# TensorE makes products that nobody reads in its waits, in a four-layer graph kernel

**Profiler page.** How to read it: one execution, slowest core, us unless ns; L and a number is a source line. 1 busy time by engine, 2 the same in 40 slices (tenths; PEclk the granted TensorE clock), 3 DMA queues, 4 the chain that set the end, 5 groups by cost and what they waited for, 6 DMA issues and landing times.

```text
span 889.6 us, 23524 instructions
## 1 busy us (share of the span) xinstructions
PE 810.4 (91%) x6360; PEld 670.2 (75%) x6360; DVE 712.3 (80%) x3093; ACT 728.6 (82%) x1793; POOL 499.7 (56%) x1129
## 2 busy tenths in 40 slices
PE   3457899999999999999999999999999999998753
PEld 2235678888888888888888888888888888776542
DVE  4544689999999999999999999999999999865541
ACT  1133789999999999999999999999999999887642
POOL 3223666766666666666666666666666665444311
PEclk9577999999999999999999999999999999998885
DMA  4332232321223223333222222222332222000000
GB/s 112 92 87 73 72 73 72 79 76 61 79 68 75 62 74 73 79 79 78 67 79 79 63 78 71 70 67 73 73 73 80 79 67 60 8 8 7 7 6 12
DMA packets 91922, 57.63 MB, mean 65 GB/s; under 512 B 10897, under 2 KB 87697, under 8 KB 91793
## 3 DMA queue, kind: packets, MB, share of 16 engines
q1 hardware_dynamic: 90016, 55.29, 23.7%
q10 hardware_dynamic: 1776, 0.85, 0.4%
HBM read 39.07 MB, written 16.78 MB: 63 GB/s over the span
## 4 chain that ended last, share of the span: by engine, by line
PE 84%; issue 4%; DMA 3%; DVE 3%; POOL 2%; ACT 2%; SPq 2%; POOLq 0%; ACTq 0%; DVEq 0%
PE small L1154 13%; PE small L1387 12%; PE small L1413 9%; PE small L1349 6%; PE s_ps L1259 6%; PE small L1337 6%; PE st_ps L1289 6%; PE o_ps L1304 6%; PE st_ps L1287 6%; PE small L1363 4%; PE small L1236 3%; PE small L1326 2%; PE small L1246 1%; DMA ks<-scratch_dram 1%; DMA bqkv_c<-in_L_gnn_bqkv_dram 1%
## 5 line engine op out<-in xcount | busy, mean ns | idle before, releaser
L942 DVE CUSTOM_DVE_ANT_0 masked<-s_ps,pen 128x256 bf16<-128x256 f32 x512 | 189.6, 412 | 21.4 <-PE s_ps L1259 21.2
L656 ACT ACTIVATE pT<-st_ps 128x512 f32<-128x512 f32 x256 | 153.8, 603 | 18.8 <-PE st_ps L1289 18.7
L1387 PE MATMUL small<-hT_rel,hTa 128*128 128x256 f32 x512 | 133.2, 394 | 0.1
L1047 DVE COPY_PREDICATED u_rel<-rel_is,small 128x512 f32<-128x512 uint16 x128 | 93.6, 731 | 21.3 <-PE small L1387 20.8
L1259 PE MATMUL s_ps<-ks,qs 96*128 96x256 bf16 x512 | 95.9, 281 | 14.4 <-DMA ks<-scratch_dram 12.8
L1387 PEld LDWEIGHTS small<-hT_rel,hTa 128*128 128x128 f32 x512 | 92.0, 195 | 12.2 <-DVE u_rel L1047 0.5
L1289 PE MATMUL st_ps<-qs,ks 98*128 98x256 bf16 x512 | 99.2, 275 | 0.0
L1287 PE MATMUL st_ps<-pen,identb 128*128 128x512 bf16 x256 | 98.2, 384 | 0.0
L419 POOL TENSOR_SCALAR vareps_ln<-moments_ln 128x2 f32<-128x2 f32 x64 | 12.4, 194 | 131.8 <-DVE moments_ln L898 131.8
L1289 PEld LDWEIGHTS st_ps<-qs,ks 98*128 98x128 bf16 x512 | 50.8, 99 | 34.7 <-issue 1.3
L1023 DVE CUSTOM_DVE_ANT_0 e_gat<-u_gat,pen 128x256 f32<-128x256 f32 x128 | 60.8, 512 | 16.7 <-ACT u_gat L722 14.0
(11 more groups left out here) (158 smaller groups left out, 2240.3 us busy)
## 6 DMA issues: line engine op xcount, KB each, us to landing
scratch_dram<-parts SPq DMA_DIRECT2D x32, 384.0 KB, 2.4
qs<-scratch_dram SPq DMA_DIRECT2D x192, 64.0 KB, 2.9
ks<-scratch_dram SPq DMA_DIRECT2D x192, 64.0 KB, 3.0
adj_i<-in_adj_dram SPq DMA_DIRECT2D x32, 256.0 KB, 2.8
x<-in_x_dram SPq DMA_DIRECT2D x32, 128.0 KB, 2.4
out_dram<-x SPq DMA_DIRECT2D x32, 128.0 KB, 1.9
hid<-in_L_gnn_W_dram ACTq DMA_DIRECT2D x2, 256.0 KB, 6.4
qs<-mT SPq DMA_DIRECT2D x32, 8.0 KB
```

What stands on the lines that cost most here:

```text
L656: act.activation(pT[:, n % R_PT], st_ps[:, s % 2], ACT.Exp, scale=QK_SCALE).then_inc(exp_done, 1)
L942: ins = dve.tensor_tensor_reduce(masked[:, t, i], s_ps[:, t, i], pen0[:, g.place(R_PEN0), t], -1.0, -LOWEST, ALU.add, ALU.min, mx[:, g.pla ...
L1387: ins = pe.matmul(bank(use)[:, t * N:(t + 1) * N], hTa[:, r, t * P:(t + 1) * P], hT_t["rel"][:, g.place(2)], start=True, stop=True)
```

**Old kernel.**

- time, median of 3: 888.8 us (887.8 to 889.31)
- profiled execution: 891.38 us, span 889.6 us
- granted clock, mean: 0.952
- TensorE busy: 810.4 us, 91%
- ScalarE, VectorE, GpSimd busy: 728.6, 712.3, 499.7 us
- DMA: 57.63 MB, mean 65 GB/s

**Task.**

```python
h = jnp.maximum(_layernorm(x), 0.0); x = x + L0(h, adj)   # 8-head attention + FFN, mask adj|adj.T|I
h = jnp.maximum(_layernorm(x), 0.0); x = x + L1(h, adj)   # graph attention
h = jnp.maximum(_layernorm(x), 0.0); x = x + L2(h, adj)   # four relations, score chosen by adj 1..4
h = jnp.maximum(_layernorm(x), 0.0); x = x + L3(h, adj)   # graph attention, then elu
return x
```

**Change tried.** Three places of TensorE's program get products of the bf16 identity with itself, 128x512 each, whose result nobody reads: 28 before the wait for the first loads; 10 in the first score chunk of graphs 0 to 3, behind the wait for the previous chunk's maximum (moved ahead) and before the wait for the stacks; and 6 ahead of the wait for the normed rows, for the first layer norm of graph 1 and for the third and fourth layer's of graphs 29, 30 and 31. They are written to PSUM banks that the next real product overwrites.

```diff
+            def keep_busy(dst, n):
+
+                for _ in range(n):
+                    pe.matmul(dst.rearrange("p (a n) -> p a n", n=P), identb[:],
+                              identb[:].rearrange("p (o n) -> p o n", o=1).broadcast_to([P, 512 // P, P]),
+                              start=True, stop=True, skip_group_check=True)
+
             pe.wait_ge(ident_ready, 2)
+            keep_busy(s_ps[:, 0].rearrange("p a n -> p (a n)"), 28)
             pe.wait_ge(first_loaded, 16 * FIRST_LOADS)
...
                 else:
+                    if (name == "front" and g.k == 1) or (name in ("rel", "gat3") and g.k > B - 4):
+                        keep_busy(bank(use)[:], 6)
                     pe.wait_ge(y_done[name], g.done(2))
...
-                if s == 0:
-                    pe.wait_ge(stack_loaded[vs], g.done(16 * 2 * SLOTS, R_STACK))
                 if g.has(1) or s > 1:
                     pe.wait_ge(s_max_done, g.part(8, s - 1))
+                if s == 0:
+                    if not g.has(4):
+                        keep_busy(s_ps[:, 0].rearrange("p a n -> p (a n)"), 10)
+                    pe.wait_ge(stack_loaded[vs], g.done(16 * 2 * SLOTS, R_STACK))
```

**After the run.** New time over old: 0.9957, so close to no change.

| | before | after |
|---|---|---|
| time, median of 5 runs each | 888.37 us (887.4 to 889.31) | 884.36 us (883.05 to 887.18) |
| ratio, 95% interval | | 0.9957 (0.9941 to 0.9973) |
| profiled execution, span | 891.38, 889.6 us | 884.61, 882.8 us |
| granted clock, mean | 0.952 | 0.973 |
| TensorE busy | 810.4 us | 825.8 us |

The change gains 3.8 us by the ratio. The two profiled executions differ by 6.8 us; that of before was 3.0 us over the median of its kernel, so the pair must not be taken as the gain. A second series with 11 runs after and 18 before gave medians of 885.9 against 887.8 us, 1.9 us apart; by its ratio, 0.9970 (0.9954 to 0.9985), the gain is 2.7 us.

What follows compares the result with a forecast made beforehand. TensorE was taken as busy without a gap at full clock while the pipeline is full, so only filling and draining could gain: 888.8 - 2.5 - 2.5 = 883.8 us, stated as 884 us, range 877.5 to 889.5.

Steps and rivals of the forecast that it cites:

- The start: Before the first loads: 28 products end near 10 us and take 1.5 us off, of which late weights hide most.
- The first graph: Filling, first graph: ten products behind six more reach past the loads' 31.17 us, warm work only pays that back: 0.
- The second graph: Filling, wait ahead of the second graph's score chunks: ten products fit into it and should give 2 us.
- The third graph: Filling, third graph's wait: ten products finish 2.8 us before the loads, the clock may have fallen again: 1 us gained.
- The fourth graph: Filling, fourth graph: nothing waited, so ten products lose 2.2 us, about half of it absorbed by small waits.
- the filling: Filling of the pipeline, start and first four graphs together: about 2.5 us gained.
- The drain: Draining of the pipeline: six products in each wait, cold runs may halve, overruns set against that: 2.5 us net gain.
- Cold runs of 4 to 8 us: Drain, 833 to 841 and 855 to 862 us: may halve, though VectorE and ScalarE then set part of the pace.
- The overruns: Drain: six products (1.3 us warm, 2.6 cold) overrun waits of 0.1, 0.9 and 1.2 us by up to 1.4 each.
- The other side: Waits at both ends: clock falls again before real work, only overruns are left, 891.5 us; slower by over 0.2%: 0.11.

**Why the prediction was right, and where a step missed.**

It forecast 884 us in a range of 877.5 to 889.5, and faster at 0.76. Measured were 884.36 us against 888.37, ratio 0.9957 (0.9941 to 0.9973), and in a second series 885.9 against 887.8.

**The main cause.** TensorE's clock is granted by what it did before. In the kernel before it fell to half in the waits of the pipeline's two ends, and the real work behind them cost double: chunks and mask products started 0.43 us apart instead of 0.22. Products that fill those waits keep the clock up more of the time: from 820 to 860 us it was 0.83 in all three traces without products of 512 columns in the drain and 0.91 to 1.00 in the five with them, and the mean over whole executions was 0.972 (11 runs) instead of 0.958 (29 runs). With the same products at the same places but 8 columns wide instead of 512, so that the waits stayed empty, the clock was 0.956 and the time 889.74 us, 0.2% above the kernel before. So the gain comes with the filled time and the clock that it holds, and not with the order of the waits or the mere presence of instructions. Products in the third and fourth layers' waits of the last three graphs alone give 1.3 us (ratio 0.9985, 0.9974 to 0.9996); those at the start and in the first four graphs alone give nothing measurable (0.9999, 0.9987 to 1.0011), as their own cost takes back most of what they gain.

The Trainium skill, page "TensorE: Matmul & The Clock Gate", section "Wait — 56ns, not 53.3ns?", states that products of 512 columns start 426.7 ns apart at the low clock and about 215.7 ns at the full one. This case's traces agree: six of them took 2.54 us from 25.75 to 28.29, 0.42 each, and ten took 2.16 us from 89.23 to 91.39, 0.216 each.

**The start: as forecast, and worth little.** The 28 products were to end near 10 us, before the first loads, and give about 1.5 us of which the late weights hide most. They ended at 10.37 us; the first query and key products started 1.45 us sooner (13.46 for 14.91), and the late weights' turns 0.1 us sooner (17.72 for 17.83), since these wait for their own loads. The sum leaves about 0.6 us for the start (2.5 less 2, 1 and the fourth graph's -1.1); 0.1 to 0.3 is seen.

**The first graph: as forecast.** It was to be neither gain nor loss. Its chunks started 1.1 us later (32.24 for 31.17) but ran warm up to 37 us, and the transposes of its maximum came 0.4 us sooner (40.16 for 40.56).

**The second graph: 2 us forecast, rather more seen.** The ten ended 0.3 us before the chunks started and the work behind ran warm; the transposes of this graph's maximum stood 3.0 us ahead (56.96 for 60.00), that is 2.6 more. Over all traces the stretch between the two maxima took 17.0 us on average with products of 512 columns (five traces) and 19.3 without (three).

**The third graph: 1 us forecast, none seen.** The forecast had the ten end 2.8 us before the loads and halved its gain for the doubt about the clock. In the first trace of the changed kernel they ended 2.80 us before, the chunks behind were cold, and TensorE's lead over the kernel before was 3.0 us ahead of them (56.96 for 60.00) and behind them (86.53 for 89.52). In two others the gap was 3.58 and 3.77 us, the chunks started warm and the clock fell 1.1 to 1.3 us into the work; on average over four traces ten products gave nothing here. With twenty products the gap was 0.93 us, the chunks and the products behind ran warm, and the medians were 884.27 against 885.9 us, with intervals that overlap.

**The fourth graph: mis-sized, the step that missed.** Ten products where nothing waited were to cost 2.2 us, about half of it absorbed by small waits. Nothing was absorbed. From the first batch of weighted values (32 products of each graph) to the second the time was 67.57 us before, 69.73 us after, and 67.59 us with these ten left out, and from there to the drain all kernels take the same 646.5 us. So a loss of 2.15 us stays whole. The kernel without them took 883.57 us, too near to the changed kernel's 884.36 and 885.9 for times alone to show it. Why the small waits of the iteration behind absorb nothing is read from what they are for and not tested: they are for ScalarE and VectorE, whose work starts from TensorE's, so they would move with it. With 1 us too much at the third graph and 1.1 at the fourth, the 2.5 us forecast for the filling were too high: the traces leave about 1 us, the runs 0.1.

**The drain: 2.5 us forecast, near in size, and hard to pin down.** The first pair of traces showed 6.0 us, but single executions differ: from the last batch of weighted values to the end the traces with products took 80.1, 81.0, 81.2, 81.6 and 83.0 us, those without 83.8, 83.8 and 86.1. That is 3.2 us on average, and the twelve runs with the drain's products alone gave 1.3. Cold runs of 4 to 8 us were to halve, unless VectorE and ScalarE set part of the pace. They do: in the first pair the stretch from the fourth layer's transposes (832.11 and 829.70 us) to the probabilities' (841.73 and 838.51) shrank only from 9.62 to 8.81 us, since a wait of 1.45 us for ScalarE's normed rows appeared in it; the same stretch one graph later shrank from 7.97 to 6.30.

The overruns came out smaller than feared. Of the waits that the forecast counted, the one of 0.9 us (808.36) got no products, as it belongs to graph 28; those that did were 0.13, 3.33, 3.24, 1.20, 1.13 and 4.26 us. Where no wait was (807 us) the six products delayed their own transpose by 0.2 us against before, though the kernel was 0.8 ahead, and the transpose behind it was 0.8 ahead again (807.56 for 808.36). It had been waiting for ScalarE in any case. In the waits of 1.20 and 1.13 us the products cost next to nothing: the fourth layer's transposes followed the third's at 1.62 and 1.57 us, and at 1.61 and 1.53 before.

**The other side.** The way to slower was that the clock falls between the products and the real work. In the first trace of the changed kernel it did so at the third graph. In the last graph the clock had already fallen in the work ahead of the products, behind waits of 1.94 and 0.78 us, so these ran cold themselves (2.77 us for six at 863.75, for 1.47 at 826.45); the work at 868.13 was warm and that from 870.39 us on cold again, as in the kernel before. In the second trace of the same kernel it fell soon after 835 us as well, and its drain took 83.0 us for 80.1. So the rival's mechanism is real in single places, but it never took the whole gain.

That the forecast came out near the measurement is partly luck. The filling was over-valued, and the whole gain is 2.7 to 3.8 us by two series, where the terms add to 5.0 and the stated 884 us lies 4.8 under the time before. What stays open is why both parts together gain 2.7 to 3.8 us and the parts alone only 1.4; the intervals are wide enough for it to be the spread of the runs, and the mean granted clock adds up: 0.958 before, 0.965 and 0.963 with one part, 0.972 with both.

**What to carry to other kernels.**

Before work is put into a wait to hold the clock, read for each place how long the wait is and at what clock the filler will run: it should end just before the wait does. Here ten products that ended 2.8 to 3.8 us too early bought nothing on average, and where no wait was left they cost their full 2.15 us to the end of the kernel; the small waits on ScalarE and VectorE behind them gave nothing back. For gains of half a per cent take the size from repeated runs and the mechanism from traces, since one pair of profiled executions showed 6.8 us where 2.7 to 3.8 are gained.

**What the hardware showed that was not expected.**

- One kernel's executions spread by 5 to 6 us on one core (882.83 to 887.88 us in 11 runs of the changed kernel, 886.41 to 892.19 in 29 of the one before), largely with the granted clock: of those 11, the five with a mean clock of 0.974 or more took 882.83 to 885.9 us, the six below that 885.71 to 887.88.
- The clock does not fall at a fixed place, nor behind a fixed gap. In the second profiled execution of the changed kernel the third graph's loads were met at full clock after a longer gap (3.77 us) than the one (2.80 us) that was met at half. It fell 1.3 us into the work behind it, where four products (67.61) took 0.95 us and the next four 1.91:

```profile
66.28 0.39 PE L1271 MATMUL s_ps<-ks,qs 96*128 96x256 bf16 x2 [3.77 <-DMA ks<-scratch_dram]
...
67.39 0.38 PE L1301 MATMUL st_ps<-qs,ks 98*128 98x256 bf16 x2
67.61 0.95 PE L1154 MATMUL small<-ident,o_sb 128*128 128x128 f32 x4
68.36 1.91 PE L1246 MATMUL small<-hT_front,wqkvT 128*128 128x256 f32 x4
```

- The short products did not hold the clock: the 28 of 8 columns, weight loads included, went by in 0.91 us, and the kernel with them had a mean clock of 0.954 to 0.958 in its 12 runs (the kernel before 0.952 to 0.960 in 29, with all products 0.968 to 0.975 in 11) and was 0.2% slower than the kernel before.
